# Splitting the last tile's first layer into 96 and 32 columns

### What does this kernel compute?

```python
e = jnp.stack([tbl_f[ids[:, f]] for f in range(27)], axis=1)      # 512 x 27 x 128
dot = jnp.einsum('bnd,bmd->bnm', e, e)
z = dot.reshape(512, 27 * 27)[:, tri_indices]                     # 351 pairs, i < j
h = jnp.concatenate([z, dense_ctx], axis=1)                       # 367
h = jnp.maximum(h @ W_top1 + b_top1, 0.0)                         # 512
h = jnp.maximum(h @ W_top2 + b_top2, 0.0)                         # 256
y = h @ W_top3
```

### What was edited?

The first layer of the last tile is made in two pieces for each chunk of outputs: for the samples of groups 12 to 14 (96 columns), and for those of group 15 (32 columns), into the two column ranges of the same PSUM region. `z3` now waits for groups 12 to 14 alone and makes the first piece of chunks 2 and 3. `w3` waits for group 15, makes the first piece of chunks 0 and 1, and then the second piece of chunks 2, 3, 0 and 1, after which ReLUs may start as before.

```diff
+LAST_AT = SETS * (GROUPS_PER_TILE - 1)
...
+            def last_layer1(m, q0, q1):
+
+                out = last_h1_ps(m).rearrange("p (s q) -> p s q", s=SET)[:, :, q0:q1]
+                for t in range(STEPS):
+                    last = nc.tensor.matmul(out, w1_at(t)[:, 128 * m:128 * (m + 1)], dots[:, t, TILES - 1, :, q0:q1], start=t == 0, stop=t == STEPS - 1)
+                return last
...
                 elif kind == "last_tile_first":
+                    pe.wait_ge(dots_out_act, DOTS_OUTS * (GROUPS - 1))
+                    pe.wait_ge(dots_out_dve, DOTS_OUTS * (GROUPS - 1))
+                    for m in (2, 3):
+                        last_layer1(m, 0, LAST_AT)
+                else:
                     tile_dots_out(n)
-                    for m in (2, 3):
-                        layer1(n, m, last_h1_ps(m)).then_inc((layer1_a, layer1_b)[m % 2], 1)
-                else:
                     for m in (0, 1):
-                        layer1(n, m, last_h1_ps(m)).then_inc((layer1_a, layer1_b)[m % 2], 1)
+                        last_layer1(m, 0, LAST_AT)
+                    for m in (2, 3, 0, 1):
+                        last_layer1(m, LAST_AT, TILE // SET).then_inc((layer1_a, layer1_b)[m % 2], 1)
                     for i, k in enumerate((2, 3, 0, 1)):
```

### Where does the old version spend its time?

One profiled execution on the slowest core, in us unless ns is written; L12 is line 12 of the kernel. 1 busy time (PEld: TensorE's weight loads), 2 busy tenths in 40 slices (PEclk: granted clock), 3 DMA queues, 4 the chain that ended last, 5 costly groups with the idle time before them and its releaser, 6 DMA issues.

```text
span 114.6 us, 3923 instructions
## 1 busy us (share of the span) xinstructions
PE 104.7 (91%) x1632; PEld 92.3 (80%) x1632; DVE 71.7 (63%) x208; ACT 66.1 (58%) x196; POOL 68.7 (60%) x77
## 2 busy tenths in 40 slices
PE   4999982999999999999996999989999899969992
PEld 4996862788778888989885999889997899859980
DVE  0199803993999999910989456692567935780111
ACT  7634309209999792962999354693537934571201
POOL 6777777777777777777777677777777400000000
PEclk9999999599999999999999999999999999999999
DMA  2999999999999519966222112112112200000000
GB/s 62 254 244 246 219 194 248 204 219 233 197 240 210 126 49 274 360 143 271 54 67 59 46 52 69 50 47 72 49 50 62 63 3 6 6 0 6 0 0 1
DMA packets 5264, 13.62 MB, mean 119 GB/s; under 512 B 1855, under 2 KB 2495, under 8 KB 4618
## 3 DMA queue, kind: packets, MB, share of 16 engines
q1 hardware_dynamic: 3070, 8.90, 31.5%
q0 software_dynamic: 2176, 4.46, 16.2%
HBM read 13.36 MB, written 0.00 MB: 117 GB/s over the span
## 4 chain that ended last, share of the span: by engine, by line
PE 64%; DVE 14%; DMA 11%; issue 4%; SPq 3%; ACT 2%; DVEq 0%; ACTq 0%
PE acc_ps L470 17%; PE dots_ps L500 17%; DMA tab<-in_pick_tables 11%; PE dots_ps L584 10%; DVE dots L185 6%; DVE onehot L322 5%; PE turn_ps L565 4%; PE acc_ps L500 4%; PE acc_ps L476 3%; DVE tab_lo L307 3%; PE turn_ps L470 3%; PE dots_ps L470 3%; SPq L208 2%; PE dots_ps L476 1%; PE acc_ps L485 1%
## 5 line engine op out<-in xcount | busy, mean ns | idle before, releaser
L290 POOL DMA_INDIRECT raw<-in_table,rows_sb x64 | 62.8, 981 | 19.5 <-issue 19.5
L185 DVE COPY dots<-dots_ps 32x48 f32<-32x48 f32 (+1 forms) x128 | 27.1, 212 | 12.6 <-PE dots_ps L584 10.4
L500 PE MATMUL dots_ps<-onehot,tab_hi 125*128 125x512 f32 (+1 forms) x80 | 28.5, 393 | 1.8 <-DVE tab_lo L307 1.6
L185 ACT COPY dots<-dots_ps 32x48 f32<-32x48 f32 (+1 forms) x128 | 24.4, 191 | 7.6 <-PE dots_ps L584 6.0
L322 DVE TENSOR_SCALAR onehot<-pick_ids_sb,pick_rows_sb 125x1024 fp32r<-125x1024 int16 x36 | 25.6, 754 | 2.8 <-DMA pick_ids_sb<-in_pick_ids 2.4
L500 PE MATMUL dots_ps<-onehot,tab_lo 125*128 125x512 f32 (+1 forms) x80 | 27.3, 379 | 0.0
L470 PE MATMUL acc_ps<-dots,tab 128*128 128x128 f32 x168 | 20.3, 278 | 0.9 <-DVE dots L185 0.8
L470 PEld LDWEIGHTS acc_ps<-dots,tab 128*128 128x128 f32 x168 | 19.2, 192 | 1.2 <-issue 0.5
L500 PEld LDWEIGHTS dots_ps<-onehot,tab_hi 125*128 125x128 f32 x80 | 15.5, 196 | 5.2 <-ACT tab_hi L379 1.6
L500 PEld LDWEIGHTS dots_ps<-onehot,tab_lo 125*128 125x128 f32 x80 | 15.7, 196 | 2.6
L172 ACT COPY emb<-turn_ps 128x256 f32<-128x256 f32 x24 | 8.5, 385 | 13.4 <-PE turn_ps L565 13.4
(11 more groups left out here) (42 smaller groups left out, 78.2 us busy)
## 6 DMA issues: line engine op xcount, KB each, us to landing
tab<-in_pick_tables SPq DMA_DIRECT2D x3, 896.0 KB
pick_ids_sb<-in_pick_ids SPq DMA_DIRECT2D x5, 256.0 KB, 13.7
raw<-in_table,rows_sb POOLq DMA_INDIRECT x64, 2.5
tab<-in_w SPq DMA_DIRECT2D x1, 1024.0 KB
tab<-in_pick_tables SPq DMA_DIRECT2D x2, 448.0 KB
dots<-in_pick_tables SPq DMA_DIRECT2D x1, 896.0 KB
tab<-in_w SPq DMA_DIRECT2D x1, 768.0 KB
w_sb<-in_w SPq DMA_DIRECT2D x1, 512.0 KB
```

What stands on the lines that cost most here:

```text
L185: last = engine_copy(dst, src)
L290: pool.indirect_dma_start(raw[:, g % RAW_RING, k, :], None, table, bass.IndirectOffsetOnAxis(rows_sb[:, at:at + 1], 0)).then_inc(last_raw_ ...
L500: return nc.tensor.matmul(pair_ps(p, s0)[:, i, s0:s1], part[0:PICK_K, p % TABLE_RING, i, EMBED * c:EMBED * (c + 1)], onehot[0:PICK_K, (p * ...
```

### How fast was the old version?

| | |
|---|---|
| time, median of 3 runs | 117.39 us (115.48 to 118.74) |
| the profiled execution's own time | 116.43 us |
| span of its trace | 114.6 us |
| TensorE matmul (PE) busy | 104.7 us, 91% |
| TensorE weight load (PEld) busy | 92.3 us, 80% |
| VectorE (DVE) busy | 71.7 us, 63% |
| ScalarE (ACT) busy | 66.1 us, 58% |
| PE's share of the chain that ended last | 64% |
| granted TensorE clock, last 30 of 40 slices | 9 tenths or more of full speed |

### What did the forecast say?

The prediction took the kernel as bound by TensorE, with one hole of 1.02 us. 56 added instructions cost 6.2 us, less 1.02 us and some 0.2 us for joints: +5.0 us, so 122.3 us, between 119.8 and 124.3 us.

### Faster or slower?

Change in run time: +7.1%.

| | before | after |
|---|---|---|
| median time | 117.47 us (115.48 to 120.04, 10 runs) | 125.57 us (123.02 to 130.53, 10 runs) |
| profiled execution's own time | 116.43 us | 129.71 us |
| span of its trace | 114.6 us | 127.9 us |
| TensorE busy | 104.7 us | 116.3 us |

The ratio of the times is 1.071, with a 95% interval of 1.055 to 1.088: the changed kernel is slower by about 8 us in the medians. The prediction was 122.3 us, in a range that ended at 124.3 us: the direction was right, the size was not. The ratios in this document are those of the fast runs, within 1.5% of the shortest of the same kernel, so they differ a little from the ratios of the medians.

A forecast was written before the change was run, and what follows sets the result against it.

The forecast's parts named there:

- The gap that is removed: TensorE's idle time between tile 2's second layer and the last tile's first layer, waiting for group 15's copies: 1.02 us saved.
- pipeline joints: In the sum for the last tile's split first layer, some 0.2 us taken off for joints.
- What an added instruction costs: Last tile's first layer: each of 56 added 32-column instructions takes 0.11 us, paced by its weight load; 6.2 us in all.
- The rival that would have made the split nearly free: First-layer loads at a transpose's pace: 0.085 us per 96-column, 0.06 us per 32-column instruction; 118.1 us; within 2%: 0.10.
- The sum: Last tile's first layer: 6.2 us for added instructions, less 1.02 us and some 0.2 us: +5.0 us, all on the path.
- The range: Time of the whole changed kernel: between 119.8 and 124.3 us around a forecast of 122.3 us.

### Why was the prediction right in direction and short in size?

The main cause of the slowdown is the doubled number of first-layer instructions, each paced by its weight load, and, nearly as large, a clock that falls in the midst of the short products. Between the end of tile 2's second layer and the end of the kernel the traces show 9.4 us more: 4.8 us net from the instructions and 4.5 us from the clock.

- **The gap that is removed, 1.02 us: right.** The prediction took it from the wait for group 15's copies. After the change TensorE starts the 96-column pieces with no gap, and with the wait alone put back the gap was 1.04 us again. The block behind the gap also took 0.24 us longer then (3.34 us against 3.10); with the 0.2 us that the prediction took off for pipeline joints, its sum of 1.2 us stands against some 1.3 us.
- **What an added instruction costs, 0.11 us, since its weight load no longer hides behind an equal stream: right.** A block of 28 instructions at 32 moving columns took 3.07 us at the full clock, against 3.13 to 3.15 us when its products were made over 128 columns at the same place. With the weights cut to 64 columns and the 32 moving columns kept, 28 took 1.63 to 1.75 us. The Trainium skill, TensorE: Matmul & The Clock Gate, section LDWEIGHTS (loading the stationary operand), counts the load by its weight columns, as columns / 1.2 in ns. Estimates by that formula are 107 ns for 128 columns and 53 ns for 64; the traces have 110 ns and 58 to 63 ns from one instruction to the next. The section Back-to-back issue gap of the same page of the Trainium skill says that the spacing is set by both the load and the matmul. The traces agree: behind a weight of one column, products with 128 moving columns started 0.11 us apart, which is their stream, and at 32 moving columns it was the cut of the weight columns that brought a block from 3.07 to 1.63 us.
- **The rival that would have made the split nearly free, loads in a transpose's shorter time (141 ns): wrong here.** The load of a first-layer weight stayed at 192 ns in the full-clock records of the 32-column pieces too.
- **The sum, +5.0 us: the instructions and the gap came out at +4.8 us, but the sum had no term for the clock, and that is the step that failed.** It priced all 56 added instructions and the layers behind them at the pace of the kernel before, which had the full clock from 24 us to its end, and it gave no reason why the clock should stay there. In the changed kernel's trace the granted clock fell to 0.50, the 1.2 GHz level, at about 115.9 us, in the midst of the 32-column products and with TensorE busy in all of its records; it stayed there until TensorE was done. The second block took 5.56 instead of 3.07 us, the second layer 3.16 instead of 1.58 us, the third 1.03 instead of 0.61 us: 4.5 us. That the fall depends on the short streams, and not on the number of instructions, is shown by the same 112 instructions with 128 columns in the second pieces: the clock stayed at 1.00, those pieces and the layers behind took their full-speed times, and the kernel took 123.08 us, less than the changed kernel's 125.57 while moving more data, against 116.36 us for the kernel before in the same set of runs.
- **The range:** its upper end, 124.3 us, lay 2.0 us above the forecast, too little for a clock term of 4.5 us. The one execution of the changed kernel with a mean clock of 0.986 took 123.02 us, inside the range; the other eleven recorded had 0.920 to 0.972 and took 124.64 us or more.

What stays open is when a stretch of short products brings the clock down. With only chunks 2 and 3 split, one 32-column block of 3.2 us had the clock at 1.00 behind it in the one trace taken, but another run of that kernel, with a mean clock of 0.959, may have seen it fall. With 64 weight columns the two 32-column blocks took 3.4 us together, and the clock stayed at 1.00 too; the length of the stretch and the pace of its columns were not told apart.

### What carries over to other kernels?

Splitting a matmul along its moving columns doubles its weight loads. Where load and stream are about equal, as here at 128 x 128 in float32 (0.11 us each: in the kernel before, products with a weight of one column, whose load is short, started 0.11 us apart as well), the second load is paid in full: weigh what the split removes (here some 1.3 us) against the number of added instructions times the load (56 x 0.11 us). Then ask what TensorE does meanwhile: a stretch of products whose streams are much shorter than their weight loads shows as fully busy and may still cost the clock, and with it the speed of everything behind it, as it did here by 4.5 us.

### What did the runs show of the hardware?

- The granted clock fell with TensorE busy in every record. From 112.40 to 115.90 us TensorE was busy for 3.50 of 3.50 us, with products of 32 columns at 0.11 us each, and from there the clock was 0.50. With 128 columns in the same products it was 1.00 through them and to TensorE's last instruction. The Trainium skill, TensorE: Matmul & The Clock Gate, section What's actually happening, says that the gate is set by how busy the array has been, and lists the lower state as that of an idle one. In this trace the lower state came with no idle time in the records, so the busy share of a profile was no sign of the level here.
- At the lower level first-layer instructions of 32 columns started 0.213 us apart instead of 0.111 us, and the record of a weight load lasted 333 ns instead of 192: the pace of the weight loads goes with the clock too.
- At the full clock the number of moving columns hardly mattered: 28 instructions with 128 weight columns took 3.07 us at 32 moving columns and 3.13 to 3.15 us at 128.
- Adding columns made the work faster: the two blocks of second pieces took 6.28 us at 128 columns, all at the full clock, and 8.63 us at 32, where the clock fell in the second.
